# Context product issued behind the second tile's scores, and two batches projected in the first frame of each attention, in a four-layer transformer kernel

**Trace summary.** How to read it: one execution, slowest core, us unless ns; L and a number is a source line. 1 busy time by engine, 2 the same in 40 slices (tenths; PEclk the granted TensorE clock), 3 DMA queues, 4 the chain that set the end, 5 groups by cost and what they waited for, 6 DMA issues and landing times. The chain is left out here.

```text
span 2497.6 us, 32140 instructions
## 1 busy us (share of the span) xinstructions
PE 1969.7 (79%) x11881; PEld 866.5 (35%) x11881; DVE 1315.3 (53%) x2906; ACT 1009.0 (40%) x1490; POOL 775.0 (31%) x836
## 2 busy tenths in 40 slices
PE   1788888455559989979999967999998457769998
PEld 0233333233325545544444431222222233333343
DVE  0666666277636666731010106888885348934444
ACT  0365665311115555552232212777777222223332
POOL 2376575454431231201010011222220435621110
PEclk9798998677859999989999986999999766779999
DMA  7234222000034234200000013223320100000000
GB/s 180 51 65 84 57 54 50 1 1 0 1 83 81 53 78 77 53 1 0 1 0 0 1 36 68 52 52 81 72 52 1 42 1 0 1 0 9 8 6 13
DMA packets 70371, 91.43 MB, mean 37 GB/s; under 512 B 13356, under 2 KB 63884, under 8 KB 65340
## 3 DMA queue, kind: packets, MB, share of 16 engines
q1 hardware_dynamic: 64648, 84.42, 16.4%
q10 hardware_dynamic: 5568, 4.96, 0.6%
HBM read 49.10 MB, written 39.85 MB: 36 GB/s over the span
## 5 line engine op out<-in xcount | busy, mean ns | idle before, releaser
L508 DVE TENSOR_REDUCE mx<-ps 128x1 f32<-128x512 f32 (+3 forms) x1536 | 765.9, 550 | 369.7 <-PE ps L272 218.6
L418 ACT ACTIVATE Pr<-ps 128x1024 f32<-128x1024 f32 (+3 forms) x768 | 616.2, 811 | 375.2 <-PE ps L249 228.8
L272 PE MATMUL ps<-Kst,Qst 63*128 63x512 bf16 (+3 forms) x1536 | 451.4, 353 | 105.5 <-DMA Kst<-parts_scratch 60.8
L249 PE MATMUL ps<-Qst,Kst 64*128 64x512 bf16 (+3 forms) x1536 | 412.0, 343 | 62.3 <-issue 39.1
L292 PE MATMUL ps<-Pr,V 128*32 128x512 f32 (+3 forms) x3072 | 344.2, 521 | 39.5 <-ACT ctxU L424 28.6
L249 PEld LDWEIGHTS ps<-Qst,Kst 64*128 64x128 bf16 x1536 | 110.5, 95 | 405.8 <-ACT Pr L418 222.7
L2324 POOL TENSOR_TENSOR ve<-mv,eps 128x4 f32<-128x4 f32 x64 | 14.1, 220 | 678.0 <-DVE mv L2313 677.9
L272 PEld LDWEIGHTS ps<-Kst,Qst 63*128 63x128 bf16 x1536 | 123.5, 95 | 247.5 <-DVE mx L508 169.4
L1163 DVE SCALAR_TENSOR_TENSOR f_shared<-ps,w_L_s_w,f_own 128x512 f32<-128x512 f32 x32 | 23.4, 749 | 262.5 <-ACT f_own L1125 227.2
L2296 PE MATMUL ps<-ident,xn 128*128 128x128 f32 x224 | 46.1, 341 | 99.2 <-POOL xn L2336 89.8
L1075 PE MATMUL ps<-f_shared,w_L_h2T 128*128 128x512 f32 x256 | 112.0, 596 | 6.2 <-ACT f_shared L1118 6.2
(11 more groups left out here) (258 smaller groups left out, 3172.4 us busy)
## 6 DMA issues: line engine op xcount, KB each, us to landing
Qst<-parts_scratch SPq DMA_DIRECT2D x48, 384.0 KB, 5.5
Kst<-parts_scratch SPq DMA_DIRECT2D x48, 384.0 KB, 8.5
parts_scratch<-qpart SPq DMA_DIRECT2D x48, 192.0 KB, 2.7
parts_scratch<-kpart SPq DMA_DIRECT2D x48, 192.0 KB, 2.7
parts_scratch<-qpart SPq DMA_DIRECT2D x48, 128.0 KB, 2.6
parts_scratch<-kpart SPq DMA_DIRECT2D x48, 128.0 KB, 2.6
parts_scratch<-qpart SPq DMA_DIRECT2D x48, 64.0 KB, 2.3
parts_scratch<-kpart SPq DMA_DIRECT2D x48, 64.0 KB, 2.3
```

The costliest lines, as they stand in the source:

```text
L249: mm = pe.matmul(out, k.Kst[rows, b.par, 2 * q + tile, P * jt:P * jt + P], k.Qst[rows, b.par, 2 * q + tile, T - W:T], start=True, stop=not ...
L272: mm = pe.matmul(ps[:, 4 + a, lo:lo + W], k.Qst[rows, n.par, pair, P * it:P * it + P], k.Kst[rows, n.par, pair, 0:W], start=True, stop=not ...
L418: act.activation(k.Pr[:, g % 2, 2 * tile:2 * tile + 2, 0:W], ps[:, 2 * tile:2 * tile + 2, 0:W], ACT.Exp).then_inc(self.s_exp.sem, 1)
L508: dve.tensor_reduce(k.mx[:, half, at:at + 1], ps[:, 4 + a, lo:lo + W], AX_X, ALU.max, negate=True).then_inc(self.s_max.sem, 1)
```

**Timings so far.**

- median of 3 runs: 2500.97 us (2496.4 to 2503.28)
- profiled execution: time / span: 2499.38 us / 2497.6 us
- mean granted PE clock: 0.885
- PE busy: 1969.7 us (79%)
- DVE busy: 1315.3 us (53%)
- ACT busy: 1009.0 us (40%)
- POOL busy: 775.0 us (31%)
- block stage, 125 to 425 us: PE, DVE, ACT busy: 253.29, 198.55, 180.40 us of 300
- alibi stage, 800 to 1075 us: PE, DVE, ACT busy: 252.47, 183.86, 157.54 us of 275
- full stage, 1575 to 1875 us: PE, DVE, ACT busy: 283.36, 253.97, 216.88 us of 300

**Computes.**

```python
def _L0_attn_ref(...):                       # kind "block", stage 0
    q = (x @ Wq.T + bq); k = (x @ Wk.T + bk); v = (x @ Wv.T + bv)
    scores = jnp.einsum('bihd,bjhd->bhij', q, k) / scale
    scores = jnp.where(blk[:, None] >= blk[None, :], scores, 0)
    probs = softmax(scores); ctx = jnp.einsum('bhij,bjhd->bihd', probs, v)
    return ctx @ Wo.T + bo
def _L1_attn_ref(...):                       # kind "alibi", stage 2: LoRA weights, linear bias,
    ...                                      # causal mask of -1e30, then softmax, @ v, @ Wp.T
def _L2_attn_ref(...):                       # kind "full", stage 4: no mask, no output projection
    ...
x = x + _L0_attn_ref(_layernorm(x)); x = x + ffn(_layernorm(x)); ...
```

**Patch.** In the masked stages pv moves behind the second tile's scores_t (at the end of even slots; before the last two fills in odd ones). In the full stage it is issued in two halves of 256 columns, with the score matmuls and the four fills spread between. The wait for a tile's banks goes to the first matmul of the tile in the new order. In frame -1, VectorE splits Q and K of batch 0; batch 1 is normalised, projected (slots 11 to 13) and split by GpSimd in frame -1 as well, so frame 0 projects nothing. In frame -1 SyncE issues the stacking of Q in slot 5, before the write of K.

```diff
@@ -129,6 +129,14 @@
 def frames(eng, body):
     for c in range(-1, NB + 1):
         body(N(None, c))
+
+
+def projecting(f, s):
+    if f.c == -1 and 11 <= s <= 13:
+        return f.plus(2), s - 9
+    if f.c != 0 and 2 <= s <= 4:
+        return f.plus(1), s
+    return f.plus(NB + 1), 0
 
 
...
@@ -239,7 +247,10 @@
 
             pe.wait_ge(self.s_exp.sem, self.s_exp.at(b, 2 * (g - 1) + tile + 1))
 
-        def score_t(b, g, tile, a):
+        def score_t(b, g, tile, a, last):
+
+            if not last:
+                ready_t(b, g, tile)
 
             q, jt = divmod(g, NT)
             W = self.width(jt)
...
@@ -279,20 +290,23 @@
                                    start=False, stop=True)
             mm.then_inc(self.s_scores.sem, len(its))
 
-        def pv(b, g):
+        def pv(b, g, lo, hi):
 
             q, jt = divmod(g, NT)
             W = self.width(jt)
-            if g == 0:
-                pe.wait_ge(self.s_v.sem, self.s_v.at(b))
-            if jt == 0:
-                pe.wait_ge(self.s_pv_sb.sem, self.s_pv_sb.at(b, q))
-            pe.wait_ge(self.s_exp.sem, self.s_exp.at(b, 2 * g + 2))
+            first, last = lo == T - W, hi == T
+            if first:
+                if g == 0:
+                    pe.wait_ge(self.s_v.sem, self.s_v.at(b))
+                if jt == 0:
+                    pe.wait_ge(self.s_pv_sb.sem, self.s_pv_sb.at(b, q))
+                pe.wait_ge(self.s_exp.sem, self.s_exp.at(b, 2 * g + 2))
             for a in range(4):
-                mm = pe.matmul(ps[32 * a:32 * a + 32, 6, T - W:T],
-                               k.V[:, b.par, jt, 4 * q + a, :], k.Pr[:, g % 2, a, 0:W],
-                               start=jt == 0, stop=jt == NT - 1, skip_group_check=True)
-            mm.then_inc(self.s_pv.sem, 1)
+                mm = pe.matmul(ps[32 * a:32 * a + 32, 6, lo:hi], k.V[:, b.par, jt, 4 * q + a, :],
+                               k.Pr[:, g % 2, a, lo - (T - W):hi - (T - W)],
+                               start=jt == 0 and first, stop=jt == NT - 1 and last, skip_group_check=True)
+            if last:
+                mm.then_inc(self.s_pv.sem, 1)
 
         misc = ps[:, 7, :]
         def transpose4(src, sig):
@@ -302,6 +316,20 @@
 
             prev, nxt = f.plus(-1), f.plus(1)
             block, full = self.kind == "block", self.kind == "full"
+            n, step = projecting(f, s)
+            if step == 2 and n.valid():
+                if s == 2:
+                    pe.wait_ge(self.s_cT_read.sem, self.s_cT_read.at(prev, 2))
+                else:
+                    pe.wait_ge(self.s_v.sem, self.s_v.at(nxt))
+                pe.wait_ge(self.s_xn.sem, self.s_xn.at(n))
+                transpose4(k.xn[:, n.par, :], self.s_xnT_ps)
+            elif step == 3 and n.valid():
+                pe.wait_ge(self.s_xnT.sem, self.s_xnT.at(n))
+                pe.matmul(misc, self.w["q"], k.xnT[:, :], start=True, stop=True).then_inc(self.s_q_ps.sem, 1)
+            elif step == 4 and n.valid():
+                pe.wait_ge(self.s_q.sem, self.s_q.at(n))
+                pe.matmul(misc, self.w["k"], k.xnT[:, :], start=True, stop=True).then_inc(self.s_k_ps.sem, 1)
             if s == 1:
                 if f.valid():
...
@@ -309,16 +337,6 @@
                 if prev.valid():
                     pe.wait_ge(self.s_mT.sem, self.s_mT.at(prev))
                     context_t(prev, 1)
-            elif s == 2 and nxt.valid():
-                pe.wait_ge(self.s_cT_read.sem, self.s_cT_read.at(prev, 2))
-                pe.wait_ge(self.s_xn.sem, self.s_xn.at(nxt))
-                transpose4(k.xn[:, nxt.par, :], self.s_xnT_ps)
-            elif s == 3 and nxt.valid():
-                pe.wait_ge(self.s_xnT.sem, self.s_xnT.at(nxt))
-                pe.matmul(misc, self.w["q"], k.xnT[:, :], start=True, stop=True).then_inc(self.s_q_ps.sem, 1)
-            elif s == 4 and nxt.valid():
-                pe.wait_ge(self.s_q.sem, self.s_q.at(nxt))
-                pe.matmul(misc, self.w["k"], k.xnT[:, :], start=True, stop=True).then_inc(self.s_k_ps.sem, 1)
             elif s == 5 and prev.valid():
...
+                    pe.wait_ge(self.s_k.sem, self.s_k.at(f.plus(2)))
                 pe.matmul(misc, k.later[:, :], k.V[:, nxt.par, :, :, 0:DH], start=True, stop=False)
                 for jt in range(1, NT):
...
@@ -388,16 +408,52 @@
 
         def frame(f):
             for s, (b, g), (pb, pg), (mb, c) in slots(f):
-                for tile in range(2):
+
+                def odd(tile, last):
                     if b.valid():
-                        ready_t(b, g, tile)
-                    for a in range(2):
-                        if b.valid():
-                            score_t(b, g, tile, 1 - a)
-                        if mb.valid():
-                            scores(mb, c, 2 * tile + a)
-                    if tile == 0 and pb.valid():
-                        pv(pb, pg)
+                        score_t(b, g, tile, 1, last)
+
+                def even(tile, last):
+                    if b.valid():
+                        score_t(b, g, tile, 0, last)
+
+                def fill(i):
+                    if mb.valid():
+                        scores(mb, c, i)
+
+                def context(lo, hi):
+                    if pb.valid():
+                        pv(pb, pg, lo, hi)
+
+                if self.kind == "full":
+                    fill(0)
+                    odd(0, False)
+                    even(0, True)
+                    fill(1)
+                    even(1, False)
+                    context(0, T // 2)
+                    odd(1, True)
+                    fill(2)
+                    context(T // 2, T)
+                    fill(3)
+                elif c % 2:
+                    odd(0, False)
+                    fill(0)
+                    fill(1)
+                    even(0, True)
+                    even(1, False)
+                    context(T - self.width(pg % NT), T)
+                    fill(2)
+                    odd(1, True)
+                    fill(3)
+                else:
+                    odd(0, False)
+                    even(0, True)
+                    fill(0)
+                    fill(1)
+                    odd(1, False)
+                    even(1, True)
+                    context(T - self.width(pg % NT), T)
                 misc_step(f, s)
 
         frames(pe, frame)
@@ -442,21 +498,22 @@
                     copy_context(prev, 1 + s // 4)
                 if self.kind == "block" and s == 13 and f.valid():
                     copy_context(f, 0)
-                if s == 2 and nxt.valid():
-                    act.wait_ge(self.s_xnT_ps.sem, self.s_xnT_ps.at(nxt))
-                    act.wait_ge(self.s_v_ps.sem, self.s_v_ps.at(nxt.plus(-1)))
+                n, step = projecting(f, s)
+                if step == 2 and n.valid():
+                    act.wait_ge(self.s_xnT_ps.sem, self.s_xnT_ps.at(n))
...
@@ -508,6 +565,17 @@
                     dve.tensor_reduce(k.mx[:, half, at:at + 1], ps[:, 4 + a, lo:lo + W], AX_X,
                                       ALU.max, negate=True).then_inc(self.s_max.sem, 1)
 
+        def split(n, src, part, at):
+
+            dve.tensor_copy(part[:, 0, :], src).then_inc(self.s_split.sem, 1)
+            dve.wait_ge(self.s_split.sem, self.s_split.at(n, at + 1))
+            dve.tensor_tensor(k.rest[:, :], src, part[:, 0, :], ALU.subtract).then_inc(self.s_split.sem, 1)
+            dve.wait_ge(self.s_split.sem, self.s_split.at(n, at + 2))
+            dve.tensor_copy(part[:, 1, :], k.rest[:, :]).then_inc(self.s_split.sem, 1)
+            dve.wait_ge(self.s_split.sem, self.s_split.at(n, at + 3))
+            dve.tensor_tensor(part[:, 2, :], k.rest[:, :], part[:, 1, :], ALU.subtract)\
+               .then_inc(self.s_split.sem, 1)
+
         def negm(n, half):
 
             if self.kind != "block":
...
@@ -551,8 +619,19 @@
             for s, _, _, (mb, c) in slots(f):
                 if mb.valid():
                     maxima(mb, c)
-                if s == 0 and f.c < NB:
+                if s == 0 and f.c != 0 and f.c < NB:
                     k.norm_stats(dve, nxt, self)
+                if s == 1 and f.c == -1:
+                    k.norm_stats(dve, f.plus(2), self)
+                if s == 3 and f.c == -1:
+                    dve.wait_ge(self.s_q.sem, self.s_q.at(nxt))
+                    dve.wait_ge(self.s_q_out.sem, self.s_q_out.at(f))
+                    split(nxt, k.qf[:, :], k.qpart, 0)
+                if s == 4 and f.c == -1:
+                    dve.wait_ge(self.s_k.sem, self.s_k.at(nxt))
+                    dve.wait_ge(self.s_split.sem, self.s_split.at(nxt, 4))
+                    dve.wait_ge(self.s_k_out.sem, self.s_k_out.at(f))
+                    split(nxt, k.kf[:, :], k.kpart, 4)
                 if s == 1 and prev.valid():
                     context(prev, 1)
                 if s == 5 and prev.valid():
...
@@ -632,20 +711,25 @@
         def frame(f):
```

(71 more changed lines are left out.)

**Outcome.** Run time went down by 1.5%.

| | before | after |
|---|---|---|
| median | 2502.12 us (4 runs) | 2461.52 us (2458.73 to 2464.89, 4 runs) |
| ratio, 95% interval | | 0.9846 [0.9827, 0.9865] |
| span of the profiled execution | 2497.6 us | 2457.8 us |
| mean granted PE clock | 0.885 | 0.89 |

The change makes the kernel 41 us (1.5%) faster, which is clear of the interval; 87 us were forecast. The time lies in the upper part of the forecast range of 2355 to 2472 us, and the gain is a little less than half of the one forecast.

What follows compares the result with a forecast made beforehand. The prediction took no engine to be full in steady frames, where a loop through the second exponential, pv and second-tile scores binds. Savings of 27 + 30 + 20 + 10 = 87 us gave 2414 us, between 2355 and 2472.

Steps and rivals of the forecast that it cites:

- The earlier start of each attention: Start of the three attention stages: sooner splits, projections out of frame 0 and a free SyncE save about 9 us each, 27 us.
- The steady frames: Slots after each stage's start: no engine is full, and moving pv out of a binding loop wins 30, 20 and 10 us.
- the forecast loop: Steady frames: second exponential, pv, the second tile's scores and the next second exponential bind; pv behind those scores leaves it.
- Full stage, 30 us forecast: Full stage: spreading the fills wins back half of about 56 us that VectorE waits for TensorE over 400 us, 30 us.
- Block stage, 20 us forecast: Block stage: a sixth of the 120 us that ScalarE waits for TensorE over the stage is won back, 20 us.
- Alibi stage, 10 us forecast: Alibi stage: the reorder wins 10 us, less than in the block stage because TensorE is fuller there.
- The way to end slower: Second-tile scores ahead of pv stop TensorE: 0.15 us in 384 slots costs 58 us, 2532 us; chance of slower 0.05.

**Why the prediction had the right side and half the size.**

**The earlier start of each attention: right in kind and about in size.** The prediction gave 9 us a stage, 27 us in all, to VectorE splitting batch 0, to batch 1 being projected while TensorE waits for the read-back, and to the row maxima no longer queuing behind batch 1's Q. With this part of the change alone the kernel took 2478.5 us against 2501.28 us, 22.8 us less (15 to 28 us by the interval), and its profiled span was 26.6 us shorter. This is the main cause of the measured gain of 41 us. In the block stage the first fill came 2.6 us earlier (3 us forecast), and the stretch from there to the first scores_t shrank from 32.3 to 23.8 us, 8.5 us (6 to 7 us forecast). In the other two stages that stretch shrank by 6.3 us (29.3 to 23.1) and 5.4 us (33.4 to 28.0). What each of the three contributed was not tried apart. The way to the 2.6 us was in part another than forecast: VectorE had K's parts ready almost 5 us sooner (40.70 us), but their write left only 1.05 us sooner (44.50 against 45.55 us), behind Q's read-back, and K's read-back 1.3 us later than before (52.40 against 51.08 us); the gain came from that read-back taking 6.7 us in place of 10.6 us.

**The steady frames: the step that failed.** The prediction said that no engine is full there, that a loop of second exponential, pv, second tile's scores binds, and that taking pv out of the loop wins back part of what ScalarE and VectorE wait for TensorE: 30, 20 and 10 us in the full, block and alibi stage. The slot order brought 17 us in all by medians, 13 us by spans. The three terms were sized by the waits of the engines that TensorE feeds, and such a wait does not tell what holds TensorE itself. In the full stage ScalarE's wait fell by 20.6 us in 300 us, and the stage gained nothing. What held TensorE differed by stage, and only in the alibi stage did the forecast loop come near it:

- *Full stage, 30 us forecast, nothing gained.* In the old order its run of scores_t took 396.6 us, and 397.0 us with the start alone changed; in the new order 400.3 us, and 397.5 us in a kernel that differs in the block stage only. The loop seemed to stand in TensorE's weight loads before (1575 to 1875 us: total us, times, longest):

```profile
PEld ps L272 <- DVE mx L508: 66.4, 145, 0.9
PEld ps L249 <- ACT Pr L418: 59.5, 71, 0.8
```

But 59.5 us in 71 waits are 0.84 us each, and 0.84 us is what a load behind a whole pv stands idle in any case: pv's own loads take 0.16 us and the next load comes 1.00 us after their start. In the slot below, the exponential had ended at 1605.36 us, 0.25 us before the load that is said to have waited for it. So most of this was pv at work and no loop, and TensorE's matmuls, as against its loads, waited for the exponential not once there. VectorE's release of the fill banks did hold the slots, in either order: with the row maxima taken over half of the columns, and nothing else changed, the stage was 25.6 us shorter in the old order and 21.5 us in the new one. And the new order gave TensorE more to do. The groups of its three main lines in 300 us (count, busy us, mean ns, idle before), before and then after:

```profile
L272 PE MATMUL ps<-Kst,Qst 63*128 63x512 bf16 x378 | 130.7, 385 | 8.4 <-DVE mx L508 8.4
L249 PE MATMUL ps<-Qst,Kst 64*128 64x512 bf16 x379 | 119.6, 381 | 7.1 <-issue 4.1 <-DMA Qst<-mT 3.0
L292 PE MATMUL ps<-Pr,V 128*32 128x512 f32 x760 | 101.2, 604 | 1.1
```

```profile
L283 PE MATMUL ps<-Kst,Qst 63*128 63x512 bf16 x378 | 137.1, 386 | 12.4 <-DVE mx L565 12.0
L305 PE MATMUL ps<-Pr,V 128*32 128x256 f32 x1512 | 120.8, 391 | 0.0
L260 PE MATMUL ps<-Qst,Kst 64*128 64x512 bf16 x377 | 120.3, 382 | 0.0
```

TensorE's idle time fell from 8.4 + 7.1 + 1.1 = 16.6 us of 300 to 12.4 us, while pv in halves took 120.8 us instead of 101.2. In a single slot of the timeline the cost is plain (weight loads, and the exponential before); before and after:

```profile
1604.34 1.02 ACT L418 ACTIVATE Pr<-ps 128x1024 f32<-128x1024 f32 x1 [0.15 <-PE ps L249]
...
1604.61 0.16 PEld L292 LDWEIGHTS ps<-Pr,V 128*32 128x32 f32 x8 [0.23 <-issue]
...
1605.61 0.09 PEld L249 LDWEIGHTS ps<-Qst,Kst 64*128 64x128 bf16 x1 [0.84 <-ACT Pr L418]
```

```profile
1576.49 0.16 PEld L305 LDWEIGHTS ps<-Pr,V 128*32 128x32 f32 x8 [0.23 <-issue]
...
1577.06 0.09 PEld L260 LDWEIGHTS ps<-Qst,Kst 64*128 64x128 bf16 x1 [0.41 <-issue]
1577.06 0.09 PEld L283 LDWEIGHTS ps<-Kst,Qst 63*128 63x128 bf16 x1
...
1577.38 0.16 PEld L305 LDWEIGHTS ps<-Pr,V 128*32 128x32 f32 x8 [0.23 <-issue]
...
1577.95 0.09 PEld L283 LDWEIGHTS ps<-Kst,Qst 63*128 63x128 bf16 x1 [0.41 <-issue]
```

From pv's first load to the next score load it is 1.00 us before and 0.57 us for each half, 1.14 us, after. By these figures the halves cost an estimated 18 us over the 128 slots of the stage. The load is late by 0.23 us in front of each pv part as well. The Trainium skill, in "TensorE: Matmul & The Clock Gate", section "The mechanism", says that a weight load overlaps with running matmuls only where their row groups differ; the trace agrees, as the loads of the two 64-row halves start together (1577.06) and those at either end of a pv part, which uses all 128 rows, stand idle for 0.23 and 0.41 us. With pv on half of the columns of three key tiles out of four, the full stage of the changed kernel was 25.7 us shorter, so TensorE's work is in the same ring as VectorE's maxima. In this ring the position of pv matters too: issued whole between the third and fourth fill, the full stage was 25.6 us longer than with halves.

TensorE's idle time is no measure of what a reorder could gain here. The full stage in the old order, with whole and then with half maxima (us; length, busy time of PE, PEld, DVE, ACT, POOL with counts, granted clock, DMA share, GB/s):

```profile
1516.80:1913.80 397.00, 367.70 (x2229) 97.70 (x2229) 317.71 (x591) 284.66 (x324) 84.12 (x83) 0.99 0.27 55
```

```profile
1495.40:1866.90 371.50, 331.10 (x2231) 88.67 (x2233) 200.38 (x590) 281.61 (x324) 84.12 (x83) 0.99 0.30 59
```

TensorE did the same matmuls, whose durations add up to 1069 us in both, and stood idle longer, 40.4 against 29.3 us. Its busy time fell by 36.6 us, as the matmuls lay more over one another.

- *Block stage, 20 us forecast, 5 to 6 us won.* The shorter slots ran into a chain that the change left as it was: GpSimd splits the next batch's K, SyncE writes it and reads it back stacked, which takes 9.0 us from issue to landing, and slot 14 needs it. In a frame before, slot 14 began 10.4 us after the issue (196.9 to 207.3 us), in a frame after 8.6 us (231.5 to 240.1 us). TensorE's matmuls waited 0.2 us for it in six frames before and 8.3 us after. With GpSimd's K split moved ahead of one context step, and nothing else, the block stage was 14.9 us shorter and the kernel took 2450.95 us. Halving pv, with that chain still in the way, changed the stage by 0.6 us; halving the maxima took 9.2 us off it, and 13.0 us in the old order, so VectorE is one link there too.
- *Alibi stage, 10 us forecast, 4 to 7 us won.* The sign and the size were about right. What TensorE's matmuls waited for on the other engines is small, but it changed hands, before (800 to 1075 us) and after (770 to 1045 us):

```profile
PE ps L292 <- ACT ctxU L424: 3.5, 9, 0.5
PE ps L249 <- ACT Pr L418: 2.9, 9, 0.3
```

```profile
PE ps L283 <- DVE mx L565: 7.6, 30, 0.3
```

Half-width maxima bring 11.3 us in the new order and 1.6 us in the old one (single runs), so VectorE holds the slots only in the new one. How the rest divides between TensorE's work (9.1 us with half of pv) and VectorE is open, as neither alone frees the stage, and that the loop named in the prediction held the old order was not shown by a run of its own.

**The way to end slower: it didn't occur, but part of it did.** The prediction feared that second-tile scores ahead of pv stop the array until the exponential has read their banks. TensorE's matmuls waited 4.5 us for the exponential in 300 us of the block stage, where they had not before, and none in the full one.

The Trainium skill, in "Perfetto Trace Analysis", section "Optimization Strategy", says to look for the gaps on the engine that is to be optimized and to ask what blocks it. The trace agrees: TensorE's gaps of 8.3 us that K's read-back ended in the block stage named the chain whose earlier start brought 14.9 us. In the full stage before the change the largest part of TensorE's gaps, 8.4 of 16.6 us, was ended by the row maxima and none by the exponential.

**What to carry to other kernels.**

When a wait of engine B for engine A is to be won back by reordering, look first at what ends A's own waits: B waited 81.7 us, and the change took 20.6 us off that for nothing. The releaser that a trace names for a weight load is to be checked against its end; here the load behind pv stood idle 0.84 us whoever was named. A way to find out which ring holds the slots, before the change is written, is to halve one engine's work in the kernel before, as the half maxima did in the old order. In a software pipeline with several rings (exponentials, maxima, read-back), a reorder that frees one ring gains only up to the next: look for the chain that must land by a fixed slot, as the K read-back here, and move its start along. The fill of the pipeline was the safer gain here, since the work moved into it went into a stretch where TensorE waited for a DMA.

**What the runs showed of the hardware.**

A pv product of 512 columns in two halves with other work between costs more time for the same columns: from its first weight load to the next score load 0.57 us a half, 1.14 us, against 1.00 us for the whole. The load behind it stood idle for 0.84 us behind a whole pv, whether the profile named the exponential (1605.61 us, before) or the row maxima (1575.68 us, with pv whole in the new order), and for 0.41 us behind a half.

In a wait of about 3 us, once a frame in the block stage, the granted clock falls to half. The profile names nothing that ended this wait (2.96 us of idle matmuls up to 223.14 us in the frame below); the scores_t behind it need the row maxima, whose DMAs were issued from 220.70 us and take 1.7 us to land, so it is probably theirs. The windows of one such frame of the changed kernel (us; length, busy time of PE, PEld, DVE, ACT, POOL with counts, granted clock, DMA share, GB/s) and a pv row of the timeline, at 226.31 us with 8 parts of 512 columns:

```profile
214.00:220.00 6.00, 5.48 (x49) 1.86 (x48) 5.44 (x16) 4.84 (x11) 5.84 (x8) 1.00 0.29 68
220.00:223.00 3.00, 0.18 (x1) 0.00 (x0) 0.64 (x2) 0.20 (x1) 2.84 (x4) 0.79 0.59 134
223.00:226.00 3.00, 2.86 (x21) 0.89 (x21) 1.52 (x4) 2.21 (x3) 2.84 (x5) 0.50 0.00 0
226.00:229.00 3.00, 3.00 (x16) 0.61 (x14) 1.57 (x6) 1.31 (x3) 0.37 (x1) 0.57 0.56 130
229.00:235.00 6.00, 4.99 (x50) 2.69 (x50) 4.61 (x14) 2.77 (x6) 4.83 (x5) 1.00 0.99 200
```

```profile
226.31 1.93 PE L305 MATMUL ps<-Pr,V 128*32 128x512 f32 x8
```

The granted clock is 0.50, the 1.2 GHz level, after TensorE stood idle, and is back at 1.00 by 229 us, when TensorE had worked again for some 5 us; a 512-column pv takes 1.93 us there and 1.06 us at full clock (the kernel before, at 205.15 us). Waits of this kind are as long before the change (18.0 us in 300) as after (18.6 us).

K's read-back at the start of the block stage took 6.7 us (52.40 to 59.06 us) once Q's had gone out 8.8 us ahead of it, and 10.6 us (51.08 to 61.66 us) right behind Q's. VectorE splits an operand in three bf16 parts in 2.3 us (35.50 to 37.84 us), where GpSimd needs 4.6 us (36.15 to 40.77 us).
